# Expert layer: rows fetched and results scattered by index beside the products, instead of sorted in memory ahead of them

### What is the reference?

```python
D_IN, D_H, D_OUT = (256, 256, 256)
D_MOE = 1024
N_EXPERTS = 8
TOP_K = 2
...
h = x @ W_in + b_in
t = h.reshape(B * S, -1)
logits = t @ W_gate + b_gate
probs = jax.nn.softmax(logits, axis=-1)
topv, topi = jax.lax.top_k(probs, TOP_K)
topv = topv / jnp.sum(topv, axis=-1, keepdims=True)
route = jnp.zeros_like(probs).at[jnp.arange(t.shape[0])[:, None], topi].set(topv)
mid = jax.nn.relu(jnp.einsum('nd,edh->neh', t, W1) + b1)
eout = jnp.einsum('neh,ehd->ned', mid, W2) + b2
moe_out = jnp.einsum('ne,ned->nd', route, eout)
out = moe_out.reshape(B, S, -1) @ W_out + b_out
...
x = x + _L1_ffn_ref(_layernorm(x, axis=-1), ...)
```

### What does the change do?

Sorted rows are no longer written to memory. A new class Prepare, run inside the experts' block, replaces Places, Route and moe_prepare: the gate's weights are multiplied into W_in so that one product of 264 columns gives a row and its logits, with the rows as partitions; the rows are stored to memory in their own order by four plain stores; and the sorted order is turned into two lists of indices a slot (source row, target row) by one-hot matrices and 32 products of 92 columns. GpSimd then fetches each tile's 256 rows by index from memory (two transfers), a tile's fetch standing in its program ahead of the scatter of an older tile, and scatters the tile's results by index (two transfers) to the place of their row, unused slots to spare rows. An unused slot fetches row 0. The addition of b_out to x moves from VectorE in the last block to GpSimd in the experts' block. moe_collect loads the results with eight plain loads, by SyncE and ScalarE, without indices; ScalarE weighs the first result, VectorE the second.

```diff
-        rows = scratch("moe_rows", [TILES * RT, D], F32)
-        results = scratch("moe_results", [TILES * RT, D], F32)
+        tokens = scratch("moe_tokens", [N, D], F32)
+        results = scratch("moe_results", [TK * N + SLOTS * P, D], F32)
         b1_cols = scratch("moe_b1", [E8, P, HB], F32)
-        place = c.sb(ctx, "moe_place", [P, NT, TK], U32)
-        share = c.sb(ctx, "moe_share", [P, NT, TK], F32)
-        expert = c.sb(ctx, "moe_expert", [P, TILES], U32)
-        moe_prepare(c, rows, b1_cols, place, share, expert)
-        moe_experts(c, rows, results, b1_cols, expert)
-        moe_collect(c, results, place, share)
...
+    def sync_loads(self, sp, w_out, b_out):
+        arg, s = self.c.arg, self.s["w_in"].sem
...
+        sp.dma_start(w_out[:, :, :], arg["L1_ffn_W_out"].rearrange("(k p) n -> p k n", p=P)).then_inc(s, 16)
+
+    def sync_stores(self, sp, tokens, b1_cols):
+        sp.wait_ge(self.s["bias_set"].sem, self.s["bias_set"].at(1))
+        sp.dma_start(b1_cols.rearrange("e p k -> p e k"),
+                     self.bias[:, 0:E8 * HB].rearrange("p (e k) -> p e k", e=E8)).then_inc(self.s["b1_sent"].sem, 16)
+        for g in range(NG):
+            sp.wait_ge(self.s["token_set"].sem, self.s["token_set"].at(4 * g + 4))
+            sp.dma_start(tokens.rearrange("(t p) d -> p t d", p=P)[:, 4 * g:4 * g + 4, :],
+                         self.token[:, 4 * g:4 * g + 4, 0:D]).then_inc(self.s["sent"].sem, 16)
+        sp.wait_ge(self.s["b1_sent"].sem, self.s["b1_sent"].at(16))
+        sp.wait_ge(self.s["owned"].sem, self.s["owned"].at(1))
+
...
+        def hidden(g):
+            for k in range(KD):
+                pe.wait_ge(self.s["xt_set"].sem, self.s["xt_set"].at(2 * g + k + 1))
+            for t in range(4 * g, 4 * g + 4):
+                if t >= 4:
+                    pe.wait_ge(self.s["token_set"].sem, self.s["token_set"].at(t - 3))
+                for k in range(KD):
+                    last = pe.matmul(ps[:, self.H_BANK + t % 4, 0:WL], self.xt[:, k, P * t:P * t + P], self.w[:, k, :],
+                                     start=(k == 0), stop=(k == KD - 1))
+                last.then_inc(self.s["hidden"].sem, 1)
...
+        pe.wait_ge(self.s["w_in"].sem, self.s["w_in"].at(16 * self.loads))
...
+        for g in range(NG):
+            hidden(g)
+            if g + 2 < NG:
+                turn(g + 2)
+        pe.wait_ge(self.s["made"].sem, self.s["made"].at(self.constants))
+        pe.wait_ge(self.s["counted"].sem, self.s["counted"].at(1))
+        pe.matmul(ps[:, self.PLACE, 0:E8], self.before[:, :], self.count[:, :], start=True, stop=True)
+        pe.matmul(ps[:, self.PLACE, E8:2 * E8], self.ones[:, :], self.count[:, :], start=True, stop=True
+                  ).then_inc(self.s["summed"].sem, 1)
+        for i in range(LISTS):
+            if i % 8 == 0:
+                pe.wait_ge(self.s["hot_b"].sem, self.s["hot_b"].at(i // 8 + 1))
+            if i == 0:
+                pe.wait_ge(self.s["scaled"].sem, self.s["scaled"].at(2))
+            last = pe.matmul(ps[:, self.LIST, 0:2 * SLOTS], self.one_b[:, i, :],
+                             self.named[:, i, :, :].rearrange("p a s -> p (a s)"), start=(i == 0), stop=(i == LISTS - 1))
+        last.then_inc(self.s["listed"].sem, 1)
...
+        def then(instruction):
+            instruction.then_inc(link.sem, 1)
+            dve.wait_ge(link.sem, link.next())
...
+        logits = self.token[:, :, D:]
+        reverse = self.rev[:, :].unsqueeze(1).to_broadcast([P, NT, E8])
+        for j, src in enumerate((logits, self.rest[:, :, :])):
+            then(dve.tensor_reduce(self.top[:, j, :], src, AX.X, ALU.max))
+            then(dve.tensor_tensor(self.same[:, :, :], src, spread(self.top[:, j, :]), ALU.is_equal))
+            then(dve.tensor_tensor(self.scored[:, :, :], self.same[:, :, :], reverse, ALU.mult))
+            then(dve.tensor_reduce(self.rank[:, j, :], self.scored[:, :, :], AX.X, ALU.max))
+            then(dve.tensor_tensor(self.pick[:, j, :, :], self.scored[:, :, :], spread(self.rank[:, j, :]), ALU.is_equal))
+            if j == 0:
+                then(dve.scalar_tensor_tensor(self.rest[:, :, :], self.pick[:, 0, :, :], FAR, logits, ALU.mult, ALU.add))
...
-        dve.wait_ge(link.sem, link.next())
-        dve.tensor_copy(expert[:, :], self.owner[:, :]).then_inc(self.placed.sem, 1)
+            then(dve.tensor_tensor(self.mine[:, j, :, :], self.pick[:, j, :, :],
+                                   self.number[:, :, :].rearrange("p e t -> p t e"), ALU.mult))
+        then(dve.tensor_reduce(self.slot[:, :], self.mine[:, :, :, :].rearrange("p j t e -> p (j t) e"), AX.X, ALU.add))
+        then(dve.tensor_scalar(self.slot_a[:, :], self.slot[:, :], 1.0 / P, -(0.5 - 0.5 / P), ALU.mult, ALU.add))
+        then(dve.tensor_scalar(self.slot_a[:, :], self.slot_a[:, :], ROUND, None, ALU.add))
+        then(dve.tensor_scalar(self.slot_a[:, :], self.slot_a[:, :], ROUND, None, ALU.subtract))
+        then(dve.scalar_tensor_tensor(self.slot_b[:, :], self.slot_a[:, :], -float(P), self.slot[:, :], ALU.mult, ALU.add))
+
+        dve.tensor_tensor(self.one_a[:, :, :], self.iota_a[:, :].unsqueeze(1).to_broadcast([P, LISTS, SLOTS]),
+                          self.slot_a[:, :].unsqueeze(2).to_broadcast([P, LISTS, SLOTS]), ALU.is_equal
+                          ).then_inc(self.s["hot_a"].sem, 1)
+        dve.wait_ge(self.s["hot_a"].sem, self.s["hot_a"].at(1))
+        dve.tensor_scalar(self.named[:, :, 0, :], self.one_a[:, :, :], self.col[:, :], None, ALU.mult
+                          ).then_inc(self.s["scaled"].sem, 1)
+        for q in range(LISTS // 8):
+            a = slice(8 * q, 8 * q + 8)
+            dve.tensor_tensor(self.one_b[:, a, :], self.iota_b[:, :].unsqueeze(1).to_broadcast([P, 8, P]),
+                              self.slot_b[:, a].unsqueeze(2).to_broadcast([P, 8, P]), ALU.is_equal
+                              ).then_inc(self.s["hot_b"].sem, 1)
+        dve.wait_ge(self.s["listed"].sem, self.s["listed"].at(1))
+        then(dve.tensor_copy(self.found[:, :, :].rearrange("p a s -> p (a s)"), ps[:, self.LIST, 0:2 * SLOTS]))
+        then(dve.scalar_tensor_tensor(self.value[:, :], self.found[:, 1, :], float(P), self.found[:, 0, :],
+                                      ALU.mult, ALU.add))
...
+        dve.tensor_scalar(self.source[:, :], self.late[:, :], 0.0, None, ALU.max).then_inc(self.s["sourced"].sem, 1)
...
+        dve.tensor_scalar(self.target[:, :], self.value[:, :], -1.0, None, ALU.add).then_inc(self.s["targeted"].sem, 1)
...
             def _(sp):
+                pr.sync_loads(sp, w_out, b_out)
+                pr.sync_stores(sp, tokens, b1_cols)
                 for u in range(TILES):
-                    e = sp.value_load(expert[0:1, u:u + 1], min_val=0, max_val=E8 - 1)
-                    if u >= 2:
-
-                        sp.wait_ge(turned.sem, turned.at(u - 1))
-                    sp.dma_start(row[:, u % 2, :, :], rows[RT * u:RT * u + RT, :].rearrange("(a p) d -> p a d", p=P)
-                                 ).then_inc(row_in[u % 2].sem, 16)
-                    if u >= BUF:
...
+                    weights(0)
...
+                    weights(2)
...
             @block.gpsimd
             def _(pool):
+                def gather(u):
+                    if u >= 2:
+                        pool.wait_ge(turned.sem, turned.at(u - 1))
+                    for a in range(SUB):
+                        at = bass.IndirectOffsetOnAxis(ap=pr.source[:, SUB * u + a:SUB * u + a + 1], axis=0)
+                        pool.indirect_dma_start(row[:, u % 2, a, :], None, tokens, at).then_inc(row_in[u % 2].sem, 16)
+
+                def scatter(u):
+                    pool.wait_ge(added.sem, added.at(SUB * (u + 1)))
+                    for a in range(SUB):
+                        at = bass.IndirectOffsetOnAxis(ap=pr.target[:, SUB * u + a:SUB * u + a + 1], axis=0)
+                        pool.indirect_dma_start(results, at, result[:, u % 2, a, :], None).then_inc(stored[u % 2].sem, 16)
+                pr.pool_constants(pool)
+                pr.pool_scale(pool)
+                pool.wait_ge(pr.s["sent"].sem, pr.s["sent"].at(16 * NG))
+                pool.wait_ge(pr.s["sourced"].sem, pr.s["sourced"].at(1))
+                gather(0)
+                gather(1)
+                pool.wait_ge(pr.s["targeted"].sem, pr.s["targeted"].at(1))
                 for u in range(TILES):
-                    pool.wait_ge(added.sem, added.at(SUB * (u + 1)))
-                    pool.dma_start(results[RT * u:RT * u + RT, :].rearrange("(a p) d -> p a d", p=P),
-                                   result[:, u % 2, :, :]).then_inc(stored[u % 2].sem, 16)
+                    if u + 2 < TILES:
+                        gather(u + 2)
+                    if u >= 1:
+                        scatter(u - 1)
+                    if u < NT:
```

(149 more changed lines are left out.)

339 lines of the change are left out of this document (193 added, 146 removed).

### What did one profiled run look like?

One profiled execution on the slowest core, in us unless ns is written; L12 is line 12 of the kernel. 1 busy time (PEld: TensorE's weight loads), 2 busy tenths in 40 slices (PEclk: granted clock), 3 DMA queues, 4 the chain that ended last, 5 costly groups with the idle time before them and its releaser, 6 DMA issues. The chain is left out here.

```text
span 1911.2 us, 28538 instructions
## 1 busy us (share of the span) xinstructions
PE 1438.0 (75%) x10307; PEld 1073.4 (56%) x10307; DVE 1089.6 (57%) x2450; ACT 898.0 (47%) x2137; POOL 308.2 (16%) x338
## 2 busy tenths in 40 slices
PE   4758889988589999789981453588868059999964
PEld 2413333334379999656760231477755059999953
DVE  3657766741655555455668647456553047777753
ACT  1503555553256666331104775366542057887731
POOL 1200000002223333200001525100010600000034
PEclk8858999998799999979995665799887579999987
DMA  2371322200200000110000000211112256766623
GB/s 68 132 99 20 49 35 35 35 2 9 81 1 2 1 1 2 34 39 1 0 23 9 1 6 14 64 35 34 34 47 88 88 188 219 222 216 217 227 85 103
DMA packets 92688, 122.59 MB, mean 64 GB/s; under 512 B 22221, under 2 KB 74051, under 8 KB 92291
## 3 DMA queue, kind: packets, MB, share of 16 engines
q1 hardware_dynamic: 86675, 105.85, 20.5%
q0 software_dynamic: 4912, 14.42, 2.1%
q10 hardware_dynamic: 960, 0.47, 0.1%
HBM read 88.60 MB, written 24.67 MB: 59 GB/s over the span
## 5 line engine op out<-in xcount | busy, mean ns | idle before, releaser
L759 DVE TENSOR_REDUCE sa_top<-ps 128x1 f32<-128x512 f32 (+3 forms) x384 | 197.2, 553 | 96.3 <-PE ps L751 65.3
L787 ACT ACTIVATE sa_probs<-ps 128x1024 f32<-128x1024 f32 (+4 forms) x192 | 150.8, 811 | 204.1 <-PE ps L772 145.6
L751 PE MATMUL ps<-sa_k,sa_q 96*128 96x512 bf16 (+3 forms) x384 | 125.5, 365 | 55.5 <-DMA sa_k<-scr_k 28.5
L1983 PE MATMUL ps<-me_h,me_w_parts 128*128 128x256 f32 x1104 | 142.0, 289 | 14.5 <-DVE me_w_parts L2058 7.9
L1983 PEld LDWEIGHTS ps<-me_h,me_w_parts 128*128 128x128 f32 x1104 | 136.8, 192 | 18.7 <-issue 15.3
L1997 PE MATMUL ps<-me_w_parts,me_mid 128*128 128x256 f32 x1104 | 136.2, 283 | 6.1 <-DVE me_result L2075 6.1
L1997 PEld LDWEIGHTS ps<-me_w_parts,me_mid 128*128 128x128 f32 x1104 | 132.3, 188 | 10.5 <-issue 10.5
L2735 ACT ACTIVATE cx_p<-ps,cx_top 128x154 f32<-128x154 f32 x256 | 97.2, 389 | 86.4 <-DVE cx_top L2799 86.4
L751 PEld LDWEIGHTS ps<-sa_k,sa_q 96*128 96x128 bf16 x384 | 35.1, 98 | 160.7 <-DVE sa_top L759 89.1
L2058 DVE TENSOR_TENSOR me_w_parts<-me_chunk,me_w_parts 128x1024 fp32r<-128x1024 f32 x92 | 112.8, 1226 | 21.4 <-ACT me_w_parts L2023 18.6
L2045 ACT ACTIVATE me_full<-ps,me_b 128x256 f32<-128x256 f32 x184 | 95.0, 517 | 57.6 <-PE ps L1983 54.5
(11 more groups left out here) (397 smaller groups left out, 3530.7 us busy)
## 6 DMA issues: line engine op xcount, KB each, us to landing
me_chunk<-in_L_ffn_W_dram SPq DMA_DIRECT2D x92, 512.0 KB, 5.4
sa_q<-scr_q SPq DMA_DIRECT2D x48, 128.0 KB, 4.8
sa_k<-scr_k SPq DMA_DIRECT2D x48, 128.0 KB, 7.7
moe_rows<-mp_zeros SPq DMA_DIRECT2D x2, 2944.0 KB, 12.7
me_row<-moe_rows SPq DMA_DIRECT2D x23, 256.0 KB, 3.8
moe_results<-me_result POOLq DMA_DIRECT2D x23, 256.0 KB, 3.2
cn_qd<-cn_qh SPq DMA_DIRECT2D x64, 64.0 KB, 2.0
scr_q<-h_part SPq DMA_DIRECT2D x6, 512.0 KB, 3.9
```

Source lines behind the costliest of these rows:

```text
L751: last = pe.matmul(c.ps[:, bank, 0:w], self.q_st[0:96, slot, h, P * sb:P * sb + P], self.k_st[0:96, slot, h, k0:k0 + w], start=True, stop= ...
L759: return dve.tensor_reduce(self.top2[:, k0 // 512, ST * h + sb:ST * h + sb + 1], self.c.ps[:, bank, 0:w], AX.X, ALU.max)
L787: return act.activation(dst, src, ACT.Exp, scale=self.width ** -0.5)
L1983: last = pe.matmul(ps[:, MID + n % 4, 0:RT], w[:, u % 2, 0, i, DM * k + P * b:DM * k + P * b + P], h[:, u % 2, j, k, :], start=(m == 0), s ...
```

### How long did it take before?

| What | us |
|---|---|
| Time, median of 3 runs (lowest to highest) | 1907.85 (1906.67 to 1907.9) |
| Profiled execution, its own time | 1912.87 |
| Its span in the trace | 1911.2 |
| TensorE busy in the span | 1438.0 (75%) |
| VectorE busy | 1089.6 (57%) |
| ScalarE busy | 898.0 (47%) |
| GpSimd busy | 308.2 (16%) |
| First instruction of the expert layer, after the span's start | 1423.17 |

### What did the forecast say?

TensorE was taken to pace the middle stretch, and waiting to fill most of the outer two. Gains of 43 and 19 less 2 make 60 us, so 1907.85 - 60 = 1848 us, range 1830 to 1868.

### Faster or slower?

Faster: a run takes 3.2% less time than it did.

The kernel takes 1844.95 us (median of 4 runs, 1842.92 to 1847.9) against 1907.26 us before (a fourth run, 1899.36 us, has joined the three that gave 1907.85); the ratio is 0.9684, 95% interval 0.9655 to 0.9713.

| Stretch | Before, us | After, us | Difference |
|---|---|---|---|
| Start of the span to the layer's first instruction (same code) | 1423.17 | 1413.49 | -9.7 |
| to the first expert product | 119.60 | 68.48 | -51.1 |
| to the issue of the last transfer of results | 299.79 | 313.74 | +13.9 |
| to the first load of the last block | 5.58 | 10.46 | +4.9 |
| to the last addition to x | 53.74 | 26.31 | -27.4 |

The account below looks back on a forecast made before the run.

Parts of the forecast that it names:

- the three stretches: Layer up to first expert product, 119.60 us, gain 43; expert products, 299.79, loss 2; behind them, 68.64, gain 19.
- the preparation of indices: First stretch: indices known at 66 us from the layer's first instruction, against 62 before.
- the rest to the first product: After the indices: two fetches (2.5 us), their landing, transposes and last weight split, about 10 us; first product at 75 to 78.
- The one-hot lists: First stretch: lists added on VectorE with 32 small products, by size some 10 us.
- The work ahead of the lists: First stretch: drops separate logit products (12.26 us of TensorE) and transposes back to rows; adds a wait for eight loads.
- those 18 us: First stretch, old kernel: after the scatters, rows drained and reloaded before the first product, put at 17 us.
- I count zero: Middle: four indexed transfers (5.1 us) and a bias add on GpSimd per 13.0 us tile, claimed to cost nothing.
- a last scatter in two pieces: End of the expert products: 2 us added for the last scatter issued in two pieces.
- 35 us: Last stretch: with plain loads, TensorE's 29 us and a first load of about 5 remain, a gain of 19.
- The wait for rows that the forecast feared: Middle: one crowded queue makes each tile wait 3 us, 23 x 3 = 69 us, ending at 1917; slower 0.03.
- most of a tile: Middle: time an indexed fetch was said to have to land, in a tile time of 13.0 us.

### Why was the prediction right?

The forecast of 1848 us (1830 to 1868) met 1844.95 us, in part by luck, because misses of its terms cancelled: it had -43, +2 and -19 us for the three stretches (to the first expert product, the products with the way to the last block, the last block), the traces show -51.1, +18.8 and -27.4.

- **Main cause: two waits for 32 indexed transfers, issued by GpSimd one after the other, are gone from the path.** Before, no product ran until GpSimd had scattered all rows to a sorted copy, and no output tile until it had fetched its rows by index, at 1.27 us a transfer. With only the sorted copy and its 32 scatters put back, the changed kernel takes 1880.5 us instead of 1848.5, and its first product comes 32.4 us later; with only the 32 fetches of the last block put back it takes 1874.8, and that block 24.9 us more. The two stretches together are 57.3 us; the change as a whole shortened the layer by 57.9 us in the execution of it profiled beside these two (488.0 to 430.1) and by 60.4 in the first one. What else the change did nearly cancels: some 19 us gained ahead of the first product, and 19 to 20 us lost in the middle and behind it.
- **First stretch: mechanism right, size short.** The forecast gave the preparation of indices 66 us and the rest to the first product about 10. The indices are there at 58.8 us (before: 62) and the product at 68.5. The one-hot lists cost some 12 us (places at 47, list at 59), where the forecast put down 10 by size alone. The work ahead of the lists is the mis-sized step: with the separate logit products and the transposes back dropped, the places are known 15 us sooner, and the forecast's 66 leaves 6 for that. Of the 51 us of this stretch 32 are the scatters. The other 19 stay when only the sorted copy is put back: there the places come 14.0 us sooner than in the kernel before, the way from the last scatter to the first product takes 8.1 us instead of 18.2, and the scatters themselves take 5.3 us longer. The forecast read those 18 us as rows drained and reloaded; in the trace of the kernel before, the rows were there 9 us ahead of the product, and TensorE waited the last 7.9 of them for the first expert weights, which the change loads and splits earlier.
- **Middle: a miss.** The step read "I count zero" for the indexed transfers and the bias addition a tile. The transfers cost next to nothing there, the addition does: some 0.8 us in each of 15 tiles. With the addition back on VectorE in the last block, where it fits in a wait for loads, the tile time (from one first product to the next) goes from 13.4 to 12.6 us, as before the change, and the kernel from 1848.5 to 1836.9. GpSimd's work per tile (5.1 us of transfers and one addition out of 13) looked harmless because only its own queue was added up, not what it does to the VectorE operation beside it. VectorE's chain to the next weight split has no slack: its 0.9 us of delay comes out as 0.73 us of waiting on TensorE.
- **Behind the middle: a small miss.** Two us were set down for a last scatter in two pieces. The second piece is issued 1.3 us after the first, but from this last issue to the first load of the next block it is 10.5 us instead of 5.6. What the 4.9 us more are made of was not found.
- **Last stretch: mechanism right, size short.** 35 us were forecast from TensorE's 29 us of products and 5 for a first load. It took 26.3: the first load did take 5.0 us, but, fed without gaps, TensorE was granted 0.97 of the full 2.4 GHz from 1815.6 us to the last addition, and its products took 20.1 us. With the indexed fetches back the clock over this stretch is 0.65 and the products take 29.5. Product time read from a starved stretch is too long for the same stretch fed.
- **The wait for rows that the forecast feared is real, and the order of two lines keeps it off.** It priced a wait for rows in each tile, from crowded queues, at 3 us and an end of 1917 us. In the changed order rows land in time in all but one tile (1.3 us, the 20th). But the margin is small: in the tile looked at, the second fetch starts at 1643.16 us and its rows are wanted at 1649.72, 6.6 us later and not "most of a tile"; a fetch that is waited for lands some 4.6 us after its start. With each older scatter put ahead of the fetch, TensorE waits 10 us in nearly every tile and the kernel takes 2064 us (a single execution on another chip, where the kernel before took 1910). Crowding is not what does that: the transfers are the same in number and size. The scatter itself waits for sums made in the middle of the next first product, and everything behind it in GpSimd's program waits too.

### What carries over to other kernels?

Many small indexed transfers issued by one engine at the edge of a stage cost most of the length of that queue: here 32.4 and 24.9 us, of some 40 each. Spread one tile's transfers beside another tile's products, and in the issuing engine's program put the transfer that is ready ahead of the one that waits for a result. See which wait ends last ahead of the first product; weights that a block loads only when it starts can be it. Work moved to GpSimd because it is idle is not free while VectorE runs two-input operations on the path: look first for an engine that is waiting (here VectorE in the last block, where 16 additions did not lengthen it). When a stage is starved, cost its products at the clock they will have once it is fed.

### What did the runs show of the hardware?

- **VectorE and GpSimd hold each other up.** Alone a weight split takes 1.23 us, the small subtraction behind it 0.42 and GpSimd's addition 0.73 to 0.74: 2.39 us together. Beside each other the three stretch to 1.59, 0.96 and 1.74, also the split, which started 0.44 us ahead of the addition. The group runs from 1639.53 to 1642.00, 2.47 us, about the sum of the three as if they had taken turns; 14 of the 16 additions look like this one (groups of 2.45 to 2.48 us). The Trainium skill, page "SBUF — State Buffer", section "Who interferes with whom", says that a VectorE instruction with two SBUF inputs contends with a GpSimd instruction that reads SBUF. The trace agrees: both VectorE operations read two SBUF tiles, and in the kernel with the additions moved away their means are 1226 and 422 ns again, from 1279 and 466.
- **Indexed transfers do not slow VectorE, but are themselves often stretched beside it.** An indexed fetch takes 0.95 us on GpSimd when VectorE rests and up to 1.84 us beside its weight splits, mean 1.50 in the kernel without the additions; VectorE's operations keep their length there. Overlap alone does not do it: in the changed kernel the fetch at 1474.92 us, which started 0.02 us ahead of a weight split, took 0.95. Why an indexed transfer is held up was not tried.
- **Indexed transfers are issued more slowly than plain ones, and from GpSimd too.** GpSimd needs 1.27 us for an indexed 128 KB. With the sorted copy put back it issues four plain loads of 128 KB in 2.22 us, and SyncE in the changed kernel four of 512 KB in 2.26. The Trainium skill, page "DMA: Bandwidth & Descriptors", section "SWDGE vs HWDGE vs iDMA", says that GpSimd's transfers have their descriptors computed in software and those of SyncE and ScalarE made by hardware. The trace shows no difference of pace between the two for plain loads (0.56 and 0.57 us each); what costs twice as much here is the indexing.
- **Left open.** The 10.5 us between the last indexed scatter and the next block's first load are there in every kernel that scatters by index (10.4 to 11.2), against 5.6 with one plain store; and the 20th tile waits 0.9 to 2.2 us for its rows in the kernels that fetch by index ahead of the scatter, and not at all in the one with the sorted copy. Whether the unused slots, which all fetch row 0 and write to spare rows, have to do with either was not tried.
